# Three fp32r terms for the 128-row part of the projections, and one semaphore for a chunk's weights and pixels

**Profiler page.** The page is one execution under the profiler, slowest core; times in us unless marked ns, Lnnn a source line. Parts: engine busy times, 40 slices in busy tenths (PEclk is TensorE's granted clock), DMA queues, the critical chain, the costliest instruction groups (busy, mean ns, idle before and its releaser), DMA issues.

```text
span 222.8 us, 5036 instructions
## 1 busy us (share of the span) xinstructions
PE 206.7 (93%) x1944; PEld 173.4 (78%) x1944; DVE 142.6 (64%) x337; ACT 99.4 (45%) x224; POOL 93.6 (42%) x113
## 2 busy tenths in 40 slices
PE   7899999888989999999999999999999999999930
PEld 3445555777889886557889999999999999999830
DVE  5254487997987983999545473737374646557482
ACT  2013374444544367434625544537262636354513
POOL 9002323976845300333288774332424242424060
PEclk9999999999999999999999999999999999999995
DMA  5999999200111113210246999999899991015503
GB/s 190 405 303 370 409 412 405 60 6 3 34 34 32 34 36 94 79 31 20 56 127 203 322 342 314 398 322 346 288 327 317 330 327 35 13 16 123 122 0 108
DMA packets 16917, 41.19 MB, mean 185 GB/s; under 512 B 3559, under 2 KB 8284, under 8 KB 16894
## 3 DMA queue, kind: packets, MB, share of 16 engines
q1 hardware_dynamic: 14188, 38.20, 48.9%
q0 software_dynamic: 2560, 2.66, 6.6%
q10 hardware_dynamic: 146, 0.01, 0.0%
HBM read 36.59 MB, written 3.66 MB: 181 GB/s over the span
## 4 chain that ended last, share of the span: by engine, by line
PE 71%; DVE 8%; DMA 6%; POOL 5%; issue 5%; ACT 3%; SPq 1%; POOLq 0%; DVEq 0%
PE banks L766 19%; PE banks L758 10%; PE banks L778 9%; PE banks L593 7%; PE banks L454 5%; PE banks L614 4%; PE banks L411 3%; PE banks L534 3%; PE banks L442 3%; DMA x_sb<-x 3%; POOL v L1100 2%; DMA y_odd_rows<-o_exp,row_i 2%; DVE pT L1301 2%; PE banks L422 2%; DMA y<-y_odd_rows 2%
## 5 line engine op out<-in xcount | busy, mean ns | idle before, releaser
L766 PE MATMUL banks<-xT,w_sb 128*128 128x98 f32 x384 | 46.3, 277 | 0.0
L766 PEld LDWEIGHTS banks<-xT,w_sb 128*128 128x128 f32 x384 | 44.2, 192 | 0.9
L1472 DVE TENSOR_TENSOR hidT<-silu_g,banks 128x490 f32<-128x490 f32 (+2 forms) x32 | 13.5, 458 | 27.8 <-ACT silu_g L1027 27.8
L1027 ACT ACTIVATE silu_g<-banks 128x490 f32<-128x490 f32 (+2 forms) x32 | 12.6, 416 | 41.0 <-PE banks L766 41.0
L1477 DVE TENSOR_TENSOR wd_lo<-w_sb,wd_hi 128x1152 fp32r<-128x1152 f32 x16 | 21.7, 1358 | 6.5 <-ACT wd_hi L1033 6.1
L1184 POOL DMA_INDIRECT y_odd_rows<-o_exp,row_i x7 | 16.6, 2373 | 18.0 <-DVE o_exp L1490 17.7
L758 PE MATMUL banks<-xT,w_sb 64*128 64x98 f32 x384 | 23.6, 275 | 0.5 <-ACT xT L1018 0.5
L758 PEld LDWEIGHTS banks<-xT,w_sb 64*128 64x128 f32 x384 | 22.2, 188 | 1.5 <-issue 0.7
L1184 POOL DMA_INDIRECT y_even_rows<-o_exp,row_i x7 | 11.0, 1577 | 28.0 <-DVE o_exp L1490 18.1
L1174 POOL DMA_INDIRECT xg<-h_rows,row_i x16 | 18.3, 1145 | 9.2 <-DVE row_i L1451 4.6
L1033 ACT CAST wd_hi<-w_sb 128x1152 fp32r<-128x1152 f32 x16 | 18.4, 1149 | 4.4 <-PE banks L778 4.4
(11 more groups left out here) (193 smaller groups left out, 379.7 us busy)
## 6 DMA issues: line engine op xcount, KB each, us to landing
w_sb<-w_exp SPq DMA_DIRECT2D x16, 1728.0 KB, 9.8
x_sb<-x SPq DMA_DIRECT2D x6, 392.0 KB, 6.8
wproj_sb<-w_proj SPq DMA_DIRECT2D x2, 396.0 KB, 7.1
h_rows<-h SPq DMA_DIRECT2D x8, 73.5 KB
y_even_rows<-h SPq DMA_DIRECT2D x8, 73.5 KB
y_odd_rows<-y_base SPq DMA_DIRECT2D x2, 294.0 KB
wp_sb<-w_patch SPq DMA_DIRECT2D x3, 192.0 KB, 4.2
wsgu_sb<-ws_gu SPq DMA_DIRECT2D x1, 576.0 KB, 8.6
```

The costliest lines, as they stand in the source:

```text
L766: last = pe.matmul(gate_at(e, f, up), w_sb[:, e % WRING, w0:w0 + 128], xT[:, e % 2, 0:CAP], start=False, stop=(close and f == f1 - 1))
```

**Old kernel.**

- time, median of 3: 224.12 us
- profiled execution, its own time: 224.62 us
- its span in the profile: 222.8 us
- granted TensorE clock, mean share of full: 0.988
- TensorE matmul busy: 206.7 us (93%)
- VectorE busy: 142.6 us (64%)
- ScalarE busy: 99.4 us (45%)
- GpSimd busy: 93.6 us (42%)

**Task.**

```python
h = einsum('bnk,ek->bne', patches, W) + b          # 784 x 768 by 768 x 192
q, k, v, u = (X @ Wq.T), (X @ Wk.T), (X @ Wv.T), (X @ Wu.T)
gate = (X @ Wg.T).reshape(B, L, h, 3)
# bar_u, s_i from cumsum(u); rope and norm of q, k; E, P, F, G, H = running sums;
# M = alpha * F + beta * G + gamma * H;  out = layernorm(q @ M) @ Wo.T
h = layernorm(h + attention(h))
h = layernorm(h + experts(h))    # sigmoid scores, each of 16 experts takes its 98 best tokens
```

**Change tried.** The 128-row part of each projection becomes three fp32r matmuls that add up in the same bank: rounded h by rounded weights, rounded h by the weights' remainder, h's remainder by rounded weights. ScalarE writes the rounded copies (weights in two parts, h in two halves), VectorE subtracts them from the originals to get the remainders. The plain h0TA stays, since the residual and the subtraction use it. The 64-row part stays in plain fp32. A chunk's weights and its first half of pixels now signal one semaphore, awaited at 32.

```diff
@@ tensors
+        wproj_hi = sproj("wproj_hi", [128, QK + VU], F32R)
+        wproj_lo = sproj("wproj_lo", [128, QK + VU], F32R)
+        h0A_hi = sproj("h0A_hi", [KA, TOKENS], F32R)
+        h0A_lo = sproj("h0A_lo", [KA, TOKENS], F32R)
@@ loads
-                sp.dma_start(wp_sb[:, 2 * c:2 * c + 2, :], w_patch[:, 2 * c:2 * c + 2, :]).then_inc(wp_in[c], 16)
-                sp.dma_start(x_sb[:, 0, 2 * c:2 * c + 2, :], x[0, c]).then_inc(x_in[0][c], 16)
+                sp.dma_start(wp_sb[:, 2 * c:2 * c + 2, :], w_patch[:, 2 * c:2 * c + 2, :]).then_inc(first_in[c], 16)
+                sp.dma_start(x_sb[:, 0, 2 * c:2 * c + 2, :], x[0, c]).then_inc(first_in[c], 16)
...
-                sp.dma_start(x_sb[:, 1, 2 * c:2 * c + 2, :], x[1, c]).then_inc(x_in[1][c], 16)
+                sp.dma_start(x_sb[:, 1, 2 * c:2 * c + 2, :], x[1, c]).then_inc(second_in[c], 16)
@@ TensorE, embed_a (and the same in embed_b)
-                pe.wait_ge(x_in[h][c], 16)
                 if h == 0:
-                    pe.wait_ge(wp_in[c], 16)
+                    pe.wait_ge(first_in[c], 32)
+                else:
+                    pe.wait_ge(second_in[c], 16)
@@ TensorE, project
                 j, q = SEQ[n], n % 2
+                terms = ((h0A_hi, wproj_hi), (h0A_hi, wproj_lo), (h0A_lo, wproj_hi))
                 if q == 0:
-                    pe.wait_ge(h0A_ready, n // 4 + 1)
+                    pe.wait_ge(proj_hi_ready, n // 4 + 3)
                 for b, w0, cs in parts:
-                    if n == 0 and b == 0:
-                        pe.wait_ge(proj_in[0], 16)
-                    if n == 0 and b == 1:
-                        pe.wait_ge(wv_ready, 2)
-                    pe.matmul(bank[4 + 2 * q + b][0:TT, 0:cs], h0TA[:, of_tile(j)], wproj_sb[:, 0, w0:w0 + cs],
-                              start=False, stop=True).then_inc((qk_psum, vug_psum)[b], 1)
+                    for term, (left_op, right_op) in enumerate(terms):
+                        if n == 0 and term == 1:
+                            pe.wait_ge(proj_lo_ready, b + 1)
+                        if q == 0 and b == 0 and term == 2:
+                            pe.wait_ge(proj_lo_ready, n // 4 + 3)
+                        last = pe.matmul(bank[4 + 2 * q + b][0:TT, 0:cs], left_op[:, of_tile(j)],
+                                         right_op[:, w0:w0 + cs], start=False, stop=(term == 2))
+                    last.then_inc((qk_psum, vug_psum)[b], 1)
@@ ScalarE, embedded_a
+                act.activation(h0A_hi[:, h * HALF:(h + 1) * HALF], bank[0][:, 0:HALF], ACT.Identity,
+                               bias=par[:, P_BA:P_BA + 1]).then_inc(proj_hi_ready, 1)
                 act.activation(h0TA[:, h * HALF:(h + 1) * HALF], bank[0][:, 0:HALF], ACT.Identity,
                                bias=par[:, P_BA:P_BA + 1]).then_inc(h0A_ready, 1)
@@ ScalarE, start of its order
+            act.wait_ge(proj_in[0], 16)
+            act.copy(wproj_hi[:, 0:QK], wproj_sb[:, 0, 0:QK]).then_inc(proj_hi_ready, 1)
+            act.wait_ge(wv_ready, 2)
+            act.copy(wproj_hi[:, QK:], wproj_sb[:, 0, QK:]).then_inc(proj_hi_ready, 1)
             embedded_a(0)
@@ VectorE
+            for part, (w0, w1) in enumerate(((0, QK), (QK, QK + VU))):
+                dve.wait_ge(proj_hi_ready, part + 1)
+                dve.tensor_tensor(wproj_lo[:, w0:w1], wproj_sb[:, 0, w0:w1], wproj_hi[:, w0:w1], ALU.subtract)\
+                    .then_inc(proj_lo_ready, 1)
+
+            def split_h0(h):
+                dve.wait_ge(h0A_ready, h + 1)
+                at = slice(h * HALF, (h + 1) * HALF)
+                dve.tensor_tensor(h0A_lo[:, at], h0TA[:, at], h0A_hi[:, at], ALU.subtract).then_inc(proj_lo_ready, 1)
+
+            split_h0(0)
...
             dot_u(0)
+            split_h0(1)
             rope(2)
```

More of the change, by code:

```diff
@@ L206, in build @@
         proj_in = [sem(f"proj_in{c}") for c in range(2)]
-        wp_in = [sem(f"wp_in{c}") for c in range(KP)]
-        x_in = [[sem(f"x_in{h}{c}") for c in range(KP)] for h in range(2)]
+        first_in = [sem(f"first_in{c}") for c in range(KP)]
+        second_in = [sem(f"second_in{c}") for c in range(KP)]
+        proj_hi_ready, proj_lo_ready = sem("proj_hi_ready"), sem("proj_lo_ready")
         h1_out = sem("h1_out")
@@ L418, in embed_b @@
                     pe.wait_ge(h0B_ready, h)
-                pe.wait_ge(x_in[h][c], 16)
+                if h == 0:
+                    pe.wait_ge(first_in[c], 32)
+                else:
+                    pe.wait_ge(second_in[c], 16)
                 for k in (2 * c, 2 * c + 1):
```

**After the run.** The kernel now needs 0.61% less time.

| | before | after |
|---|---|---|
| time, median | 224.32 us (8 runs) | 222.88 us (8 runs) |
| ratio, 95% interval | | 0.9939 (0.9919 to 0.9958) |
| profiled execution, its own time | 224.62 us | 222.8 us |
| its span | 222.8 us | 221.0 us |
| TensorE / VectorE / ScalarE busy | 206.7 / 142.6 / 99.4 us | 204.9 / 145.0 / 101.4 us |

What follows compares the result with a forecast made beforehand. TensorE was taken to bound the first 40 us: 3.1 us saved, 0.4 lost at the first pair, 2.7 ahead at 39, 2.1 carried into the scores; 224.1 - 2.1 = 222.0, put at 222.1. Range 221.2 to 223.6 us.

Steps and rivals of the forecast that it cites:

- a saving of 0.19 us on each matmul: Projections: three fp32r terms at 0.53 us replace a 0.72 us plain matmul, 16 times, saving 3.1 us of TensorE.
- The wait at the first pair: First pair: ScalarE's added roundings bring the low part of the pixels at about 14.8, TensorE wants 14.4: 0.4 us lost.
- the added work is otherwise free: ScalarE's four roundings (0.5 to 0.6 us each) and VectorE's four subtractions (about 0.47 each) lie mostly where both wait.
- VectorE doesn't follow in full: VectorE's run from the reduction at 35.75 to the first mask at 40.51 is nearly full; 2.1 us reaches the scores.
- nothing later takes it back: After the scores: the 2.1 us stays, since the expert stage waits for nothing that starts at a fixed time.
- The merged semaphores: Load waits ahead of the projections: merging them changes nothing, as both loads were awaited already.
- The feared outcome: Projections: full-width fp32r terms cost half a plain matmul, 0.36 us, giving up to 229.9 us; chance of slower 0.08.

**Why the prediction was right in direction and range, and too large.**

**The main cause.** The 128-row part of the projections takes TensorE 2.35 us for a pair of tiles in place of 2.83, and TensorE is what everything in the first 35 us waits for. The kernel went from 224.32 to 222.88 us, ratio 0.9939. With only the semaphores merged it took 224.29 us against 224.31, with all the rounding and subtracting but the plain matmul 224.31 against 224.31: no part of the change makes the kernel faster except the three terms themselves.

**The step that failed: a saving of 0.19 us on each matmul.** The forecast had 0.72 us for a plain matmul and 0.53 for three terms; the saving was 0.12. The terms were sized right: 0.18 us a product, from twelve products in 2.35 us and four in 0.89 when two of the three terms were left out. The plain matmul was taken too long: the 2.90 us for the first pair, from 13.99, were the length of a merged stretch in the timeline. Of it 0.16 is the end of the last matmul in the pipeline, beside which the embedding already runs (it starts at 16.73), and 0.08 is lost behind the first instruction. At the second pair 0.18 is lost, at both ends, where the tile's shape changes: before the change the first instruction is 0.41 us ahead of the second and the last 0.44 ahead of the embedding, against 0.33 between neighbours. The fp32r pair pays the same, 0.26 and 0.29 against 0.17 and 0.19. What the products can save is therefore eight instructions of 0.33, 2.66, less twelve of 0.18, 2.17: 0.49 us a pair, where the forecast had 0.76. Three pairs less 0.25 for the wait below make 1.22 us; TensorE was 1.23 ahead after the third pair. The forecast had 2.1 there, which is more than its own terms give: three pairs of 0.76 less 0.4 are 1.9.

**The wait at the first pair was right.** The forecast gave 0.4 us for ScalarE's rounding ahead of its old result. Waiting for h's remainder cost TensorE 0.25 us in one execution and 0.45 in another, where the pixels had landed earlier and the projection weights had not. It was 0.42 in a third. With the first pair's products reordered so that those with the remainder come last, the pair took 0.26 us less, VectorE's first mask came 0.26 us earlier, and the kernel took 222.08 us against 224.31 for before. The change put a chain of roundings and subtractions between the arrival of the projection weights and TensorE. Timeline of the changed kernel, ScalarE's roundings and VectorE's last subtraction ahead of the first pair:

```profile
12.08 0.53 ACT L931 CAST wproj_hi<-wproj_sb 128x408 fp32r<-128x408 f32 x1 [1.23 <-DVE wproj_sb L1242]
...
12.52 0.58 ACT L837 ACTIVATE h0A_hi<-banks,par 128x392 fp32r<-128x392 f32 x1
...
13.00 0.58 ACT L839 ACTIVATE h0TA<-banks,par 128x392 f32<-128x392 f32 x1
13.61 0.57 DVE L1374 TENSOR_TENSOR h0A_lo<-h0TA,h0A_hi 128x392 fp32r<-128x392 f32 x1 [0.38 <-ACT h0TA L839]
```

**That the added work is otherwise free was right.** VectorE's four subtractions and ScalarE's four roundings, 4.4 us of busy time together, cost nothing that the measurement shows: with the plain matmul in place of the terms the kernel took 224.31 us against 224.31, and its first mask came 28.00 us after the start of the projections, 27.95 before. A subtraction of 392 elements took 0.57 us, where the forecast had 0.47.

**That VectorE doesn't follow in full was partly wrong.** The forecast carried to the scores only what the reduction before the fourth pair gained, since VectorE's run from there to the first mask looked full. The reduction came 1.10 us earlier, the mask 1.59: that run held 0.5 us of waiting for the fourth pair, which fell away (4.76 us before, 4.27 after). With three terms in the first two pairs alone, the mask's lead was 0.57. The chain that ended last shows the same: before the change it stays on TensorE to 39.23, behind the fourth pair, and after it leaves TensorE at 29.92, within the third pair, and goes on through VectorE. What a still faster fourth pair would bring is therefore little; no run tested it alone.

**That nothing later takes it back was wrong, by 0.3 us.** Between the mask and the first use of the coefficients the lead shrinks from 1.59 to 1.30 us, as one coefficient product of VectorE takes 0.57 us in place of 0.27 (below). The lead of 1.30 fits the measured 1.4 us. That the forecast of 2.1 missed by no more is in part luck: the price of the plain matmul (0.8 us over three pairs) and the slip in the sum (0.2) made it too large, and so did the 0.3 lost here, while the cheaper wait (0.15) and the 0.5 that VectorE gained beyond the reduction, which it had not foreseen, took part of that back.

**The merged semaphores** change nothing, as forecast: 224.29 us with them alone.

**The feared outcome**, fp32r products at half the cost of a plain matmul, 0.36 us each, did not come: they cost 0.18, and the plain one 0.66.

**What to carry to other kernels.**

Price a matmul by the distance between starts inside a run of equal ones; the length of a merged stretch divided by its count holds the drain and the ends too, and the new form pays those as well. When operands are split for cheaper products, put the products that need the operand made last at the end: one reordering won back 0.26 us. And look for the next limit before going on: with two of the three terms left out as well, TensorE gave up 5.8 us more (32 products of 0.18) and the kernel only 2.6, as the chain then ran through GpSimd, ScalarE and VectorE.

**What the runs showed of the hardware that was not expected.**

**A VectorE operation twice as long beside GpSimd.** The product for the last coefficients, 98 x 48 elements, takes 0.27 us in all four kernels whose third and fourth pairs are plain and in the one with a single term, and 0.57 us in the changed kernel, in its second profile and with the products reordered. In the changed kernel it starts at 43.86 while GpSimd is at three multiplications of v, of 0.5 us each. Its timeline of GpSimd:

```profile
42.87 1.48 POOL L1118 TENSOR_TENSOR v<-vug,vcoef 98x192 f32<-98x192 f32 x3
```

They end at 44.35, and VectorE's product, which began at 43.86, ends at 44.43. With three terms in the first two pairs alone, the timeline of GpSimd and then that of VectorE:

```profile
43.54 1.49 POOL L1127 TENSOR_TENSOR v<-vug,vcoef 98x192 f32<-98x192 f32 x3
```

```profile
45.01 0.27 DVE L1321 SCALAR_TENSOR_TENSOR coef<-small,cst 98x48 f32<-98x48 f32 x1
```

Here GpSimd ends at 45.03, and VectorE starts its product at 45.01 and takes 0.27. The Trainium skill, page "SBUF — State Buffer", section "Who interferes with whom", says that a VectorE instruction with two SBUF inputs contends with a GpSimd instruction that reads SBUF, and the page's summary of rules for kernel authors says that the second of the two to issue is blocked until the first has finished. By that rule, these traces agree: VectorE's product has two SBUF inputs and ends just behind GpSimd's third multiplication. The kernel before shows it too, at the same product for the other half of the tokens, 16 us later; its timeline of VectorE and then that of GpSimd:

```profile
61.73 0.57 DVE L1294 SCALAR_TENSOR_TENSOR coef<-small,cst 98x48 f32<-98x48 f32 x1
```

```profile
61.70 1.48 POOL L1100 TENSOR_TENSOR v<-vug,vcoef 98x192 f32<-98x192 f32 x3
```

So it is nothing that the new products do: in all eight profiles this later product stands beside GpSimd's multiplications of v and takes 0.57 or 0.58 us. No run here moved GpSimd's work alone to prove it. The effect is that the faster kernel moved VectorE into GpSimd's time and paid 0.3 us for it.

**Where the tile's shape changes, TensorE loses 0.1 us or more.** Going from 64 x 98 to 128 x 98, the last old instruction of the second pair starts 0.43 us ahead of the first new one (22.50 and 22.93, 0.34 between two of its kind), and the first new one 0.41 ahead of the next in place of 0.33. From 128 x 98 to 128 x 64 the distance is 0.10 too long, with plain fp32 and with fp32r alike. From 128 x 98 to the 128 x 128 of the embedding behind the first pair nothing is lost (15.95 to 16.13, 0.18). The 0.08 behind the first instruction isn't the shape's alone: behind the wait for h's remainder, where the shape stays, the first product too is 0.26 ahead of the next in place of 0.17 (14.23 to 14.49). What the engine does there, no run here shows.
